# Maxima over partitions by matmuls and row maxima, part of the loads on ScalarE's queue, and a rewritten first-batch order

## The edit

The two reductions over partitions leave GpSimd. A matmul with the identity turns the column of maxima into a row in yP, VectorE takes the row maximum, and a matmul with a row of ones spreads it to all partitions; for the five weight maxima VectorE first puts them on a diagonal. The small loads and the W2-side loads are issued by ScalarE instead of SyncE. The numbers of the set-up steps in PLAN and nearly all in FIRST are rewritten; in PLAN the other steps keep theirs, and LAST keeps its own.

```diff
--- before.py
+++ after.py
@@ -36,66 +35,60 @@
 PLAN = dict(
...
-    ema_norm=(-14.94, 0), tap_max=(-22.75, 0), tap_scale=(-19.25, 0), constants=(-14.8, 0), w_max=(-11.3, 0),
-    w_scale=(-8.11, 0), w1_high=(-7.55, 0), w1_low=(-6.55, 0), w2_high=(-1.35, 0), w2_low=(-3.99, 0),
...
+    share=(-3.91, 0), fetch=(-1.81, 0), fetch_tail=(-0.59, 0), ema_norm=(-17.06, 0), tap_max=(-29.21, 0),
+    tap_scale=(-19.34, 0), constants=(-13.94, 0), w_max=(-14.03, 0), w_scale=(-7.49, 0), w1_high=(-7.65, 0),
+    w1_low=(-6.53, 0), w2_high=(-3.85, 0), w2_low=(-4.98, 0), tap_turn=(-27.27, 0), tap_top=(-22.31, 0),
+    tap_spread=(-18.81, 0), w_turn=(-12.97, 0), w_top=(-8.45, 0), w_spread=(-9.69, 0),
...
 FIRST = dict(
     PLAN,
...
-    row_stats=(-23.75, 0.1), variance=(-22.83, 0.05), invert=(-25.62, 0.1), shift=(-22, 0.6),
-    norm=(-21.5, 0.55), transpose=(-19.36, 0.15), gelu=(-19.4, 0.7), square=(-17.15, 0.6), keep_x=(-19.1, 0.65),
-    bound_ss=(-11.15, 0.45), invert_ss=(-11.21, 0.7), tap0=(-12.05, 0.7), tap1=(-8.9, 0.5), tap2=(-7.71, 0.9),
-    mix_hi=(-7.6, 0.6), mix_lo=(-9.53, 0.45), unit=(-9.19, 0.35), unit_turn=(-16.35, 1.3),
-    unit_hi=(-8.21, 0.25), unit_lo=(-7.25, 0.25),
...
+    row_stats=(-23.7, 0.1), variance=(-23.05, 0.05), invert=(-27.49, 0.44), shift=(-21.52, 1.66),
+    norm=(-21.5, 0.43), transpose=(-20.02, 0.54), gelu=(-19.09, 0.7), square=(-17.76, 0.94),
+    keep_x=(-18.37, 0.97), bound_ss=(-9.52, 0), invert_ss=(-13.35, 0.38), tap0=(-11.5, 0.63), tap1=(-8.68, 0.5),
+    tap2=(-8.41, 0.9), mix_hi=(-7.69, 0.8), mix_lo=(-9.43, 0.83), unit=(-9.19, 0.3), unit_turn=(-9.66, 0.4),
+    unit_hi=(-8.29, 0.25), unit_lo=(-7.25, 0.25), inv=(-2.29, 0), ema_dot=(-2.1, 0), ema_sum=(-0.35, 0),
...
@@ -212,6 +205,9 @@
         gam = sb("gam", [P, D])
         bet = sb("bet", [P, D])
         amax = sb("amax", [P, 6])
+        ones = sb("ones", [8, P])
+        tops = sb("tops", [8, 2])
+        spread = sb("spread", [8, 5])
         gmax = sb("gmax", [P, 6])
         sc = sb("sc", [P, 24])
 
@@ -308,9 +304,13 @@
         ema_ss = sem("ema_ss")
         ema_rn = sem("ema_rn")
         tap_amax = sem("tap_amax")
-        tap_gmax = sem("tap_gmax")
+        tap_turned = sem("tap_turned")
+        tap_topped = sem("tap_topped")
+        tap_shown = sem("tap_shown")
+        w_turned = sem("w_turned")
+        w_topped = sem("w_topped")
+        w_shown = sem("w_shown")
         amax_ready = sem("amax_ready")
-        gmax_ready = sem("gmax_ready")
         ss_bounded = sem("ss_bounded")
         rn_ready = sem("rn_ready")
         xh_done = sem("xh_done")
@@ -447,13 +447,8 @@
             xv = x.rearrange("b (t p) d -> b p t d", p=P)
             for i in range(NT // 2):
                 sp.dma_start(x_sb[:, 0, 2 * i:2 * i + 2], xv[0, :, 2 * i:2 * i + 2]).then_inc(x0_loaded[i], 16)
-            for dst, src in small_loads:
-                sp.dma_start(dst, src, allow_slow_non_contiguous=True).then_inc(small_loaded, 16)
             for dst, src in w1_loads:
                 sp.dma_start(dst, src).then_inc(w1_loaded, 16)
-            sp.wait_ge(padded, 1)
-            for dst, src in w2_loads:
-                sp.dma_start(dst, src, allow_slow_non_contiguous=True).then_inc(w2_loaded, 16)
             for n in range(1, B):
                 sp.dma_start(x_sb[:, n], xv[n]).then_inc(x_loaded[n - 1], 16)
 
@@ -504,6 +499,7 @@
 
             nc.gpsimd.memset(b1s[:, :], 0.0)
             nc.gpsimd.memset(b2s[:, :], 0.0).then_inc(padded, 1)
+            nc.gpsimd.memset(ones[:, :], 1.0)
             nc.gpsimd.memset(mhalf[:, :], -0.5)
             nc.gpsimd.memset(e_base[:, :], NATURAL)
             nc.gpsimd.memset(ident[:, :], 0.0)
@@ -541,14 +537,6 @@
                 pool.wait_ge(ema_ss, 1)
                 nc.gpsimd.tensor_tensor(ema_n[:, 1:2], ema_n[:, 0:1], mhalf[:, 0:1], ALU.pow).then_inc(ema_rn, 1)
 
-            def tap_max():
-                pool.wait_ge(tap_amax, 1)
-                nc.gpsimd.partition_all_reduce(gmax[:, 0:1], amax[:, 0:1], P, RMAX).then_inc(tap_gmax, 1)
-
-            def w_max():
-                pool.wait_ge(amax_ready, 1)
-                nc.gpsimd.partition_all_reduce(gmax[:, 1:6], amax[:, 1:6], P, RMAX).then_inc(gmax_ready, 1)
-
             def w2_low():
                 sub = nc.gpsimd.tensor_tensor
                 pool.wait_ge(w2_split, 1)
@@ -614,13 +602,19 @@
                     nc.gpsimd.tensor_tensor(out_sb[:, b, t], out_sb[:, b, t], z[:, g, i],
                                             ALU.add).then_inc(pool_result, 1)
 
-            run({"final": final, "invert": invert, "ema_norm": ema_norm, "tap_max": tap_max, "w_max": w_max,
+            run({"final": final, "invert": invert, "ema_norm": ema_norm,
                  "w2_low": w2_low, "invert_ss": invert_ss, "mix_lo": mix_lo, "exponent": exponent, "low": low,
                  "z_invert": z_invert, "times_gamma": times_gamma, "plus_beta": plus_beta})
 
 
         @block.scalar
         def _(act):
+            for dst, src in small_loads:
+                act.dma_start(dst, src, allow_slow_non_contiguous=True).then_inc(small_loaded, 16)
+            act.wait_ge(padded, 1)
+            for dst, src in w2_loads:
+                act.dma_start(dst, src, allow_slow_non_contiguous=True).then_inc(w2_loaded, 16)
+
             def w1_high():
                 act.wait_ge(scales_ready, 1)
                 nc.scalar.activation(w1h[:, :, EM:EM + M], w1s[:, :, EM:EM + M], ACT.Copy, scale=sc[:, 7:8])
@@ -763,10 +757,14 @@
                                              apply_absolute_value=True))
                 nc.vector.reduce_max(amax[:, 0:1], kabs[:, :], AX.X).then_inc(tap_amax, 1)
 
+            def tap_top():
+                dve.wait_ge(tap_turned, 1)
+                nc.vector.reduce_max(tops[0:1, 0:1], yP[0:1, 0:P], AX.X).then_inc(tap_topped, 1)
+
             def tap_scale():
 
-                dve.wait_ge(tap_gmax, 1)
-                link(ts(col(0), gmax[:, 0:1], SCALE_MIN, None, ALU.max))
+                dve.wait_ge(tap_shown, 1)
+                link(ts(col(0), yP[:, P:P + 1], SCALE_MIN, None, ALU.max))
                 link(nc.vector.reciprocal(col(1), col(0)))
                 ts(kmix_s[:, :, :], kmix[:, :, :], col(1), None, ALU.mult).then_inc(taps_ready, 1)
 
@@ -797,11 +795,17 @@
                 nc.vector.tensor_reduce(amax[:, 5:6], b2s[:, :], AX.X, ALU.max,
                                         apply_absolute_value=True).then_inc(amax_ready, 1)
 
+            def w_top():
+                dve.wait_ge(w_turned, 1)
+                link(nc.vector.reduce_max(tops[0:5, 1:2], yP[0:5, 0:P], AX.X))
+                ts(spread[0:5, :], ident[0:5, 0:5], tops[0:5, 1:2], None, ALU.mult).then_inc(w_topped, 1)
+
             def w_scale():
 
 
-                dve.wait_ge(gmax_ready, 1)
+                dve.wait_ge(w_shown, 1)
                 dve.wait_ge(taps_ready, 1)
+                link(nc.vector.tensor_copy(gmax[:, 1:6], yP[:, P:P + 5]))
                 ts(col(6), gmax[:, 2:3], SCALE_MIN, None, ALU.max)
                 link(ts(col(2), gmax[:, 4:5], col(1), SCALE_MIN, ALU.mult, ALU.max))
                 link(tt(col(2), col(2), gmax[:, 1:2], ALU.max))
@@ -1035,7 +1039,7 @@
                 tt(out_sb[:, b, t], out_sb[:, b, t], z[:, g, i], ALU.add).then_inc(result_ready, 1)
 
             run({"ema_norm": ema_norm, "tap_max": tap_max, "tap_scale": tap_scale, "constants": constants,
-                 "w_max": w_max, "w_scale": w_scale, "w1_low": w1_low, "row_stats": row_stats,
+                 "w_max": w_max, "tap_top": tap_top, "w_top": w_top, "w_scale": w_scale, "w1_low": w1_low, "row_stats": row_stats,
                  "variance": variance, "shift": shift, "norm": norm, "bound_ss": bound_ss, "unit_lo": unit_lo,
                  "tap1": tap1, "tap2": tap2, "inv": inv_, "ema_sum": ema_sum, "sim_max": sim_max,
                  "familiar": familiar, "gate": gate_, "argmax": argmax, "masked": masked, "low8": low8,
@@ -1064,6 +1068,25 @@
                     pe.wait_ge(ems_ready, n + 1)
                 else:
                     pe.wait_ge(ohT_ready, n + 1)
+
+            def tap_turn():
+                pe.wait_ge(consts, 1)
+                pe.wait_ge(tap_amax, 1)
+                mm(yP[0:1, 0:P], amax[:, 0:1], ident[:, :], start=True, stop=True).then_inc(tap_turned, 1)
+
+            def tap_spread():
+                pe.wait_ge(tap_topped, 1)
+                mm(yP[:, P:P + 1], ones[0:1, :], tops[0:1, 0:1], start=True, stop=True).then_inc(tap_shown, 1)
+
+            def w_turn():
+                pe.wait_ge(consts, 1)
+                pe.wait_ge(amax_ready, 1)
+                pe.wait_ge(taps_ready, 1)
+                mm(yP[0:5, 0:P], amax[:, 1:6], ident[:, :], start=True, stop=True).then_inc(w_turned, 1)
+
+            def w_spread():
+                pe.wait_ge(w_topped, 1)
+                mm(yP[:, P:P + 5], ones[0:5, :], spread[0:5, :], start=True, stop=True).then_inc(w_shown, 1)
 
             def transpose(n, t):
```

(53 more changed lines are left out.)

## The computation

```python
xn  = (x - mean) / sqrt(var + 1e-5)                       # x: (4, 1024, 256) fp32, over the last axis
out = gelu(xn); u = out / max(|out|, 1e-12)                # attention part
sim = u @ u.T per batch, strictly causal; seq = max over the past (row 0: u . ema)
gate = 1 - alpha + alpha * exp(-tau * (w * seq + (1 - w) * (u . ema)))
attn = out * gate
xm = k0 * xn[t-1] + k1 * xn[t] + k2 * xn[t+1]              # feed-forward part, taps per column
h  = xm @ W1[p] + b1[p]; y_p = h @ W2[p] + b2[p]           # 9 paths
p* = argmax(tanh(xm @ Wo1 + bo1) @ Wo2 + bo2)
ffn = layernorm(xn + y_p*) * gamma + beta
result = x + attn + ffn
```

## Baseline

| | |
|---|---|
| time, median of 3 runs | 279.18 us (276.13 to 281.72) |
| span of the profiled execution | 277.5 us |
| VectorE busy | 224.3 us, 81% of the span |
| TensorE matmul busy | 199.6 us, 72% |
| GpSimd busy | 162.9 us, 59% |
| ScalarE busy | 140.3 us, 51% |
| first to last of the twelve W2-side loads issued by SyncE | 10.41 to 16.93 us |
| inputs of the row-norm power, written by VectorE | from 30.48 us |
| first transpose of unit rows (TensorE) | 41.21 us |

### Its profile

How to read it: one execution, slowest core, us unless ns; L and a number is a source line. 1 busy time by engine, 2 the same in 40 slices (tenths; PEclk the granted TensorE clock), 3 DMA queues, 4 the chain that set the end, 5 groups by cost and what they waited for, 6 DMA issues and landing times. The chain is left out here.

```text
span 277.5 us, 4372 instructions
## 1 busy us (share of the span) xinstructions
PE 199.6 (72%) x1360; PEld 126.9 (46%) x1360; DVE 224.3 (81%) x559; ACT 140.3 (51%) x335; POOL 162.9 (59%) x175
## 2 busy tenths in 40 slices
PE   0320005899699768997998699998969999797420
PEld 0210002555465446663765376665535766473310
DVE  4432836856999996999999999999996896879876
ACT  1374019377674763966486339665635541340220
POOL 3202023410947735274899647789967479579882
PEclk9999999999999997997999799999998999999985
DMA  5679200021013004000320060041005104201022
GB/s 152 134 140 355 75 0 1 0 67 35 1 38 65 0 7 95 1 2 13 106 60 0 23 155 1 1 121 57 2 0 128 50 1 102 75 0 55 24 77 76
DMA packets 20955, 15.92 MB, mean 57 GB/s; under 512 B 6322, under 2 KB 20932, under 8 KB 20932
## 3 DMA queue, kind: packets, MB, share of 16 engines
q1 hardware_dynamic: 20932, 15.64, 21.4%
HBM read 11.17 MB, written 4.46 MB: 56 GB/s over the span
## 5 line engine op out<-in xcount | busy, mean ns | idle before, releaser
L1108 PE MATMUL simP<-uT 128*128 128x512 f16 (+3 forms) x288 | 62.0, 352 | 2.7 <-DVE smax L901 2.7
L586 POOL TENSOR_TENSOR hl<-hm,hh 128x512 f16<-128x512 f32 x32 | 41.9, 1309 | 36.3 <-ACT hh L718 36.2
L1127 PE MATMUL hP<-xmT,w1h 128*128 128x512 f16 x160 | 42.0, 385 | 2.9 <-DVE hm L969 2.1
L1108 PEld LDWEIGHTS simP<-uT 128*128 128x128 f16 x288 | 27.3, 104 | 23.0 <-issue 8.6
L1167 PE MATMUL yP<-w2h,hh 128*128 128x256 f16 x128 | 35.5, 277 | 0.0
L1168 PE MATMUL yP<-w2h,hl 128*128 128x256 f16 x128 | 35.4, 277 | 0.0
L1169 PE MATMUL yP<-w2l,hh 128*128 128x256 f16 x128 | 35.3, 276 | 0.0
L1084 PE MATMUL shortP<-ident,unit_st 128*128 128x128 f32 x64 | 14.5, 334 | 26.4 <-ACT unit_st L663 24.7
L901 DVE TENSOR_REDUCE smax<-simP 128x1 f32<-128x512 f32 (+3 forms) x48 | 26.1, 544 | 4.6 <-PE simP L1108 4.6
L723 ACT ACTIVATE z<-z,zb,zr 128x256 f32<-128x256 f32 x32 | 18.2, 593 | 22.2 <-DVE zb L1005 22.1
L599 POOL TENSOR_TENSOR z<-z,gam 128x256 f32<-128x256 f32 x30 | 24.8, 831 | 7.8 <-ACT z L723 7.8
(11 more groups left out here) (145 smaller groups left out, 446.5 us busy)
## 6 DMA issues: line engine op xcount, KB each, us to landing
mask_sb<-onehots SPq DMA_DIRECT2D x16, 256.0 KB, 3.9
out<-out_sb SPq DMA_DIRECT2D x14, 256.0 KB, 2.8
x_sb<-in_L_attn_x SPq DMA_DIRECT2D x3, 1024.0 KB, 10.4
x_sb<-in_L_attn_x SPq DMA_DIRECT2D x4, 256.0 KB, 3.4
w1s<-in_L_ffn_W SPq DMA_DIRECT2D x2, 288.0 KB, 4.7
w2s<-in_L_ffn_W SPq DMA_DIRECT2D x1, 512.0 KB
mask<-onehots SPq DMA_DIRECT2D x8, 64.0 KB, 3.8
tB<-onehots SPq DMA_DIRECT2D x16, 32.0 KB, 3.0
```

What stands on the lines that cost most here:

```text
L586: nc.gpsimd.tensor_tensor(hl[:, g, q - 1], hm[:, m % 4], hh[:, g, q - 1], ALU.subtract).then_inc(lo_done, 1)
L1108: last = mm(bank[:, 0:w], u[:, i * KD + k, t * P:(t + 1) * P], u[:, j * KD + k, lo * P:hi * P], start=(n == 0), stop=(n == len(terms) - 1))
L1127: last = mm(hP[H % 2][:, :], (w1h, w1l)[i][:, k, cols], xmT[:, b % 2, j * KD + k, g * GW:(g + 1) * GW], start=(n == 0), stop=(n == len(ter ...
```

## Timing with the edit

Run time went down by 5.3%.

The changed kernel takes 262.83 us (median of 4 runs, 260.95 to 263.71) against 278.13 us (median of 4, 276.13 to 281.72) for the kernel before: a ratio of 0.9472, 95% interval 0.940 to 0.9543, or about 14.7 us off. The profiled execution spans 261.3 us, 16.2 us less than before. That is a little more than the change gives: the profile before is of the run of 279.18 us, and the two fastest runs of that kernel took 276.13 and 277.09 us.

A forecast was written before the change was run, and what follows sets the result against it. GpSimd, and behind it VectorE, were taken to bound the set-up before the first batch's matmuls. About 6 us less idling plus 6 us earlier start, about 12 us off 279.2, gave 267 us, 261 to 273 in eight cases of ten.

The forecast's parts named there:

- The cause named: Set-up before the first batch's matmuls: GpSimd's idling of 5.96 to 8.61 us is the price of switching between reduction and arithmetic.
- The shift ahead of the router: Set-up up to the router: less idling and an earlier start, 6 + 6, together take about 12 us off.
- VectorE's idling between the weight maxima and the router: From 27.2 to 48.9 us: about 7 us of idling should vanish, less 1 to 2 us for new handoffs.
- an earlier start of that stretch: The stretch from the first weight maximum starts 4 to 8 us earlier; constants await no power, W2 is issued before 16.5 us.
- A shift at the start reaches the end: From 60 us on VectorE is busy 175 of 195 us, so later batches give nothing back and need no more.
- W2's earlier issue: Set-up: W2, until now issued only at 16.5 us, helps the stretch from the weight maxima start 4 to 8 us earlier.
- The fear on the other side: Before the first Gelu: nineteen ScalarE loads and the tap maximum delay norms and W2, first order stalls: 282 us; slower 0.02.
- each turn and spread: Set-up: the turns and spreads on TensorE and the row maxima cost under 1 us a step.

## Looking back

### Why the prediction was right, and where its terms were off

The forecast was 267 us, 261 to 273; measured were 262.8 us against 278.1 us. The main cause of the gain is that GpSimd no longer changes between its reduction over partitions and ordinary arithmetic, which it did four times in the set-up, with the first batch's norms, constants and scales waiting behind it. With the two reductions alone taken to TensorE and VectorE, and loads and order as before, the kernel took 264.6 us against 276.8 us on the same chip: about 12 of the 14.7 us that the ratio gives.

**The cause named was right.** The prediction read GpSimd's idle stretches of 6 to 9 us as the price of these changes. Two more runs show it. With only the maxima put back on GpSimd, the changed kernel took 285.8 us, and idle stretches of 7.78, 6.80, 5.69 and 6.96 us stood before the two reductions and the powers behind them. With each reduction done twice, the kernel before did not change (278.6 against 278.0 us), and the second of a pair followed without idle time: a reduction costs 0.4 us, the change of work the rest.

The Trainium skill, GPSIMD Engine Reference, section 2.1 (Instruction dispatch), says that the first call to a freshly loaded kernel on this engine pays a load of instruction memory of about 6 us, which the profile shows as no instruction. Five of the six stretches ahead of a reduction, two each in the three traces that have them, took 5.69 to 6.24 us and agree with it; the sixth took 7.78 us. The runs add that the way back to ordinary arithmetic costs 6.8 us or more too, and that it is paid at each change. That the time goes into loading code is the page's word: the traces show a pair of configuration instructions at the start of each stretch, and the two DMA queues for instructions moved as much with the reductions as without (0.18 and 0.10 MB).

**The shift ahead of the router was 10.3 us, not 12.** The router is the first matmul group on the scaled weights. The prediction put 6 us on VectorE's idling between the weight maxima and the router, and 6 us on an earlier start of that stretch. The start moved from 27.2 to 20.8 us, 6.5 us, close to its term. The stretch itself shrank from 21.7 to 17.9 us, 3.8 us instead of 6: the idling went (VectorE is busy 17.28 of 17.90 us), but VectorE has 55 instructions there instead of 41, among them the constants, which the new order put behind the weight maxima, and the new row maxima. The prediction took its work there as fixed. With the reductions alone moved and the old order kept, the router came 12.2 us earlier; the new order took 1.6 us of that back: its row statistics stand behind the tap maximum too, and its norms begin at 15.6 instead of 12.0 us (with the loads on SyncE in both).

**"A shift at the start reaches the end" missed what came behind the router.** The prediction counted nothing there. In the profiles the kernel before took 228.6 us behind the router and the changed one 222.7 us, 5.9 us less. The rewritten first-batch order accounts for 3.6 us: two kernels that differ in it alone, both without the reductions and with the loads on SyncE, and both profiled within 0.4 us of their medians, took 226.1 and 222.6 us there. Of these, 2.5 us lie in one stretch of the first batch, in which TensorE waited 2.1 us in the old order for a bank of its output memory that VectorE had yet to read; with the new order this wait is gone. The remaining 2.5 us, between the kernel before (228.6) and the reductions alone moved (226.1), both in the old order, are not shown to be the change's: the profiled run before took 279.2 us and that kernel's two fastest 276.1 and 277.1 us. In the whole kernel's time the order gives only about 1.6 us (264.6 to 263.0 us), for it brings the router later. So the forecast of 12 us came as near to 14.7 as it did partly by luck: it was too high ahead of the router and too low behind it.

**The loads.** The prediction let W2's earlier issue help to bring the weight maxima forward. It did not: with the loads put back on SyncE the changed kernel took 263.0 us, the same, and the maxima began at 20.4 instead of 20.8 us. W2 was near the path all the same: in the old order, with the loads on SyncE and the reductions moved, VectorE waited 1.47 us for the loads with W2. Issued from 0.81 us on ScalarE instead of 2.83 us behind x on SyncE, the small loads landed no sooner (VectorE's first instruction began at 11.45 us; at 11.09 us with the loads back). The Trainium skill, DMA: Bandwidth & Descriptors, section "Issuing engines are not separate DMA queues", says that transfers started by different engines run on the same DMA engines and interleave, and that only the issuing time is saved; these numbers agree. The fear on the other side was real in kind: under the old order the move of the loads made the kernel 4.9 us slower (269.5 against 264.6 us), since the norms stood behind the tap maximum, which waited for its loads until 13.1 us, and ScalarE issued loads until 15.65 us, ahead of its first Gelu. In the new order VectorE's first instruction waits for these loads wherever they are issued, so the move costs nothing there, and the three parts do not add: the maxima give 12 us, the loads cost 5 us with the old order and nothing with the new one, and the order gives 7 us with the moved loads but only about 2 us (264.6 to 263.0 us) without them.

**The new steps.** The prediction gave each turn and spread under 1 us. That held: VectorE waited 0.4 us for a spread and, with the reductions alone moved, 0.65 to 0.77 us for a turn.

What stays open: how much of the 2.5 us between 228.6 and 226.1 us belongs to the change, and how much of the 4.8 us by which the old order's stretch behind the router is longer with the moved loads (230.9 against 226.1 us). Half of the 4.8 us lies in a stretch where TensorE's granted clock was 0.88 against 1.00.

### What to carry to other kernels

Idle time on GpSimd ahead of a custom instruction, and again ahead of the next ordinary one, that names no releaser, was a change of work here: count the changes and not the instructions, and look at what stands behind them. A maximum over partitions of a few columns is done by a transposing matmul, a row maximum and a spreading matmul for well under a microsecond a step (0.59 us a matmul, 0.27 us a row maximum), on engines that idled here. When a change has parts, time them singly: here one gave 12 us, one gave nothing or cost 5 us, and one gave under 2 us by itself and mostly hid the cost of the second.

### What the hardware showed unexpectedly

The way back from a reduction to ordinary arithmetic is not free: 8.61 and 6.84 us before, 6.80 and 6.96 us with the maxima put back, 8.57 and 7.09 us with each reduction doubled. The second figure of each pair is no wait for data: in the kernel before VectorE had written the power's inputs about 9 us ahead of its start, with the maxima put back about 12 us (34.18 to 46.07 us). The inputs of the first came 1.4 to 1.7 us after GpSimd was free, so these figures can hold some wait.

Ahead of a reduction the stretch begins when GpSimd is free and not when the data are there. In the kernel before, the second reduction's input was written at 30.6 us, 4.5 us into a stretch of 6.24 us; with the maxima put back it was there 2.7 us before GpSimd was free, and the stretch was 5.69 us. So a change overlaps with a wait for data: ahead of that reduction it cost the kernel before 1.8 us at most, less than its idle time.

GpSimd's power for four row norms took 1.0 us in the kernel before, when VectorE was idle, and up to 3.1 us in the changed one, beside VectorE's taps: the two powers together fill 4.61 instead of 2.05 us. The earlier start gave back a little of itself there.
